# Weights laid out at launch, fewer weight transposes, no unread matmuls and new instruction orders in a four-layer kernel

### Which function is being tuned?

```python
# 1: state space, N = 64
A = -softplus(A_log)
B_t = x @ WB.T + bB                       # WB 64 x 256
Delta = softplus(x @ Wd.T + bd)           # Wd 1 x 256
dA = exp(A * Delta)
dB = (dA - 1) / (A + EPS) * B_t
Ct = concat([1, cumprod(dA, axis=1)[:, :-1]])
s = cumsum(dB / (Ct + EPS), axis=1)
Y = (Ct * Ct * s) @ Wo.T + bo             # Wo 256 x 64
# 2: linear with a rank-32 correction
Y = x @ W.T + b + (x @ V_r) @ C.T         # W 256 x 256
# 3: attention over the full width, 1024 x 1024 scores per batch
Q, K, V = x @ wq.T, x @ wk.T, x @ wv.T
out = softmax(Q @ K.T / 4) @ V
Y = out.transpose(0, 2, 1).reshape(B, S, D) @ wo.T
# 4: ternary MLP with a low-rank fast path, hidden 1024, rank 16
h = bitlinear(x, w_fc) + gate * (x @ v.T @ fast_b.T @ u.T)
Y = bitlinear(relu(h) ** 2, w_proj)
def bitlinear(x, w):
    scale = clip(mean(abs(w), axis=1), 1e-5)
    return x @ (clip(round(w / scale), -1, 1) * scale).T
```

### What does the change do?

- The program that launches the kernel writes the weights into eight contiguous arrays. W, wv, Wo, V_r, C and wo arrive already transposed, wo with its rows in the order in which the attention's output is read, and the rows are in the order of the partitions.
- All weights are loaded by one DMA each from SyncE's queue; ScalarE issued eight of the transfers before.
- The steps that transposed Wo, the rank factors, v and o are gone. The product of the rank factors stays on TensorE, two matmuls of 256 columns, and VectorE adds W to it while it takes the sums for the centring. The permutation of wo on VectorE is gone. wo's scale by 1 / (A + EPS) is one ScalarE operation in SBUF.
- The ten `l0_warm` steps are gone.
- All step lists are new. In the front VectorE now does `num`, `rden`, `z`, `s`, `w`, `xs` ahead of `fc_sign`, `scales` and `pr_sign`, and TensorE does `l0_out` ahead of the transposes of the MLP's weights. The loop and the last batch have the same steps as before, permuted.

```diff
 PE_FIRST = steps("""
-    ssm_T.0 wo_T.0 l0_warm.0 rank_T.0 lin.0 qk_v.0 o_T.0 l0_proj.0 u_T.0 l0_proj.1 l0_warm.1 l0_warm.2 v_T.0
-    big_T.0 l0_warm.3 u_fast.0 big_B.0 fc_T.0 fc_T.1 pr_T.0 l0_warm.4 pr_T.1 pr_scales.0 u_sum.0 l0_out.0
-    l0_out.1 h_T.0 l0_out.2 l0_warm.5 l0_warm.6 l0_out.3 l0_warm.7 f0_out.0 f0_out.1 f0_out.2 h_B.0 l0_warm.8
-    l0_warm.9 f0_out.3 G.0 G.1 V.0 V.1
+    ssm_T.0 lin.0 l0_proj.0 l0_proj.1 qk.0 u_T.0 v_T.0 big_T.0 u_fast.0 big_B.0 l0_out.0 l0_out.1 fc_T.0 fc_T.1
+    l0_out.2 pr_T.0 pr_T.1 pr_scales.0 l0_out.3 f0_out.0 u_sum.0 f0_out.1 h_T.0 f0_out.2 f0_out.3 h_B.0 G.0 G.1
+    V.0 V.1
 """)
 PE_STEPS = steps("""
-    scores.0 scores.1 scores.2 scores.3 pv.0 scores.4 pv.1 l0_proj.0 scores.5 l0_proj.1 scores.6 wo.0 scores.7
-    pv.2 pv.3 pv.4 wo.1 pv.5 l0_out.0 l0_out.1 wo.2 pv.6 l0_out.2 pv.7 l0_out.3 low.0 wo.3 f0_out.0 fc.0
-    f0_out.1 fc.1 fc.2 f0_out.2 low.1 fc.3 f0_out.3 fc.4 fc.5 fc.6 fc.7 proj.0 proj.1 proj.2 proj.3 G.0 G.1 V.0
-    V.1
+    scores.0 scores.1 scores.2 scores.3 pv.0 scores.4 pv.1 l0_proj.0 scores.5 wo.0 l0_proj.1 scores.6 pv.2 pv.3
+    pv.4 scores.7 wo.1 l0_out.0 l0_out.1 pv.5 l0_out.2 wo.2 pv.6 l0_out.3 pv.7 low.0 wo.3 f0_out.0 fc.0 fc.1
+    f0_out.1 fc.2 f0_out.2 low.1 f0_out.3 fc.3 fc.4 fc.5 fc.6 fc.7 proj.0 proj.1 proj.2 proj.3 G.0 G.1 V.0 V.1
 """)
 PE_LAST = steps("""
-    scores.0 scores.1 scores.2 scores.3 pv.0 scores.4 pv.1 scores.5 wo.0 pv.2 scores.6 pv.3 pv.4 wo.1 scores.7
+    scores.0 scores.1 scores.2 scores.3 pv.0 pv.1 scores.4 wo.0 pv.2 scores.5 scores.6 pv.3 pv.4 wo.1 scores.7
     pv.5 wo.2 pv.6 pv.7 low.0 wo.3 fc.0 fc.1 fc.2 low.1 fc.3 fc.4 fc.5 fc.6 fc.7 proj.0 proj.1 proj.2 proj.3
 """)
 ACT_FIRST = steps("""
...
 DVE_FIRST = steps("""
-    l0_stat.0 l0_stat.1 l0_stat.2 ssm_norm.0 l0_lo.0 take.0 l0_stat.3 A_coef.0 l0_lo.1 wo_center.0 l0_lo.2
-    w_lo.0 l0_lo.3 o_perm.0 v_norm.0 b_center.0 fc_scale.0 u_gate.0 lin_center.0 o_center.0 biggest.0 fc_sign.0
-    pr_scale.0 delta.0 big_diag.0 scales.0 cum.0 pr_sign.0 num.0 rden.0 z.0 s.0 w.0 xs.0 u_parts.0 h_bound.0
-    l0_res.0 v_parts.0 f0_stat.0 l0_res.1 f0_stat.1 f0_lo.0 l0_res.2 f0_stat.2 f0_lo.1 w_lo.1 h_one.0 f0_lo.2
-    l0_res.3 f0_stat.3 f0_res.0 f0_lo.3 a_stat.0 f0_res.1 a_stat.1 f0_res.2 a_lo.0 h_scale.0 a_stat.2 f0_res.3
-    a_stat.3 a_lo.1 a_lo.2 w_lo.2 a_lo.3 w_lo.3 w_lo.4 G.0 G.1 V.0 V.1
+    l0_stat.0 l0_stat.1 ssm_norm.0 l0_lo.0 l0_stat.2 l0_stat.3 A_coef.0 l0_lo.1 l0_lo.2 l0_lo.3 w_lo.0 take.0
+    lin_center.0 fc_scale.0 u_gate.0 wo_center.0 v_norm.0 b_center.0 pr_scale.0 o_center.0 delta.0 cum.0 num.0
+    biggest.0 rden.0 big_diag.0 z.0 s.0 w.0 xs.0 fc_sign.0 scales.0 l0_res.0 pr_sign.0 f0_stat.0 l0_res.1
+    f0_stat.1 l0_res.2 f0_lo.0 w_lo.1 f0_stat.2 f0_lo.1 u_parts.0 l0_res.3 f0_stat.3 f0_lo.2 f0_res.0 v_parts.0
+    w_lo.2 h_bound.0 f0_lo.3 a_stat.0 f0_res.1 h_one.0 a_stat.1 w_lo.3 a_lo.0 f0_res.2 a_stat.2 f0_res.3 a_lo.1
+    a_stat.3 a_lo.2 w_lo.4 a_lo.3 h_scale.0 G.0 G.1 V.0 V.1
...
+                for step_, o, i, s in (("w_ssm", m_in[:, :], ssm, "ssm"), ("w_wo", wo_ssm[:, :], wo_rows, "wo"),
+                                       ("w_small", s_in[:, :], small, "small"), ("w_lin", n_lin, lin, "lin"),
+                                       ("w_qk", xb[:, 0:4, :], qk, "qk"), ("w_vo", xb[:, 4:8, :], vo, "vo"),
+                                       ("w_fc", n_fc, fc, "fc"), ("w_pr", n_pr, pr_w, "pr")):
+                    if step == step_:
+                        sp.dma_start(o, i).then_inc(w_loaded[s], 16)
...
-                if step == "wo_T":
-
-                    pe.wait_ge(w_loaded["wo"], 64)
+                if step == "lin":
+
+                    pe.wait_ge(w_loaded["small"], 16)
                     bank = prep_bank(s)
                     for k in range(KD):
-                        last = pe.transpose(bank[0:N, 0, k * P:(k + 1) * P], n_wo[:, k, :], ident[:, :])
-                if step == "rank_T":
-
-                    pe.wait_ge(w_loaded["lin"], 64)
-                    bank = prep_bank(s)
-                    for k in range(KD):
-                        pe.transpose(bank[0:R, 0, k * P:(k + 1) * P], n_vr[:, k, :], ident[:, :])
-                        last = pe.transpose(bank[0:R, 1, k * P:(k + 1) * P], n_c[:, k, :], ident[:, :])
-                if step == "lin":
-
-                    bank = prep_bank(s)
-                    pe.wait_ge(prep_ev, PREP.index(("rank_T", 0)) + 1)
-                    for k in range(KD):
-                        for o in range(KD):
-                            dst = bank[:, 0, k * D + o * P:k * D + (o + 1) * P]
-                            pe.matmul(dst, n_lin[:, o, k * P:(k + 1) * P], ident[:, :], start=True, stop=False)
-                            last = pe.matmul(dst, vrT[:, k * P:(k + 1) * P], cT[:, o * P:(o + 1) * P], start=False,
-                                             stop=True)
-                if step == "qk_v":
-
-                    pe.wait_ge(w_loaded["qk"], 32)
-                    pe.wait_ge(w_loaded["v"], 16)
+                        last = pe.matmul(bank[:, 0, k * D:(k + 1) * D], vrT[:, k * P:(k + 1) * P], cT[:, :],
+                                         start=True, stop=True)
+                if step == "qk":
+
+                    pe.wait_ge(w_loaded["qk"], 16)
                     bank = prep_bank(s)
                     for k in range(KD):
                         for e in range(KD):
-                            pe.matmul(bank[:, 0, k * D:(k + 1) * D], n_q[:, e, k * P:(k + 1) * P], n_k[:, e, :],
-                                      start=(e == 0), stop=(e == KD - 1))
-                    for k in range(KD):
-                        for e in range(KD):
-                            last = pe.transpose(bank[:, 1, k * D + e * P:k * D + (e + 1) * P],
-                                                n_v[:, e, k * P:(k + 1) * P], ident[:, :])
-                if step == "o_T":
-
-                    pe.wait_ge(o_ready, KD)
-                    bank = prep_bank(s)
-                    for e in range(KD):
...
-                if step == "l0_warm":
-                    if j == 0:
-                        pe.wait_ge(ones_ready, 1)
-                    for i in range(8):
-                        pe.matmul(ps_T[:, 0, P:512], ones_row[:, :], ones_row[:, 0:1].broadcast_to([65, 384]),
-                                  start=True, stop=True)
...
-                if step == "wo_T":
+                if step == "wo_scale":
                     act.wait_ge(a_step, 5)
-                    prep_copy(s, lambda bank: [(wo_ssm[0:N, :], bank[0:N, 0, 0:D], al[0:N, 6:7])])
-                if step == "rank_T":
-                    prep_copy(s, lambda bank: [(vrT[:, :], bank[0:R, 0, 0:D], 1.0), (cT[:, :], bank[0:R, 1, 0:D], 1.0)])
+                    act.wait_ge(w_loaded["wo"], 16)
+                    act.activation(wo_ssm[0:N, :], wo_ssm[0:N, :], ACT.Copy, scale=al[0:N, 6:7]).then_inc(wo_scaled, 1)
...
-                    f, s, c, w = ((f_lin, lin_centered, 4, "lin") if step == "lin_center" else
-                                  (f_o, o_centered, 8, "o_T"))
-                    dve.wait_ge(prep_ev, PREP.index((w, 0)) + 1)
-                    dve.tensor_reduce(cm[:, c:c + 2], f, AX_X, ALU.add).then_inc(s, 1)
+                    f, s, c = (f_lin, lin_centered, 4) if step == "lin_center" else (f_o, o_centered, 8)
+                    if step == "lin_center":
+                        dve.wait_ge(prep_ev, PREP.index(("lin", 0)) + 1)
+                        dve.wait_ge(w_loaded["lin"], 16)
+                        for k in range(KD):
+                            last = dve.scalar_tensor_tensor(out=f[:, k, :], in0=f[:, k, :], scalar=1.0,
+                                                            in1=n_lin[:, k, :], op0=ALU.mult, op1=ALU.add,
+                                                            accum_out=cm[:, c + k:c + k + 1])
+                        last.then_inc(s, 1)
+                    else:
+                        dve.wait_ge(w_loaded["vo"], 16)
+                        dve.tensor_reduce(cm[:, c:c + 2], f, AX_X, ALU.add).then_inc(s, 1)
                     dve.wait_ge(s, 1)
...
-                if step == "o_perm":
-                    dve.wait_ge(w_loaded["o"], 16)
-                    for e in range(KD):
-                        for i in range(2):
-                            last = dve.tensor_copy(o_perm[:, e, i * P:(i + 1) * P].rearrange("p (c q) -> p c q", c=2),
-                                                   n_o[:, e, :].rearrange("p (q j c) -> p j c q", j=2, c=2)[:, i])
-                        last.then_inc(o_ready, 1)
...
+def rows(a):
+
+    import numpy as np
+    return np.ascontiguousarray(a.reshape(-1, P, a.shape[1]).transpose(1, 0, 2))
+
+
+def laid_out(i):
+
+    import numpy as np
+    f = np.float32
+    ssm = np.zeros((P, AT_U + 8 * R16), f)
+    ssm[0:N, 0:256], ssm[N:P, 0:256] = i["L0_attn_WB"], i["L0_attn_Wd"]
```

(89 more changed lines are left out.)

134 lines of the change are left out of this document (38 added, 96 removed).

### What does the profiler show before the change?

One profiled execution on the slowest core, in us unless ns is written; L12 is line 12 of the kernel. 1 busy time (PEld: TensorE's weight loads), 2 busy tenths in 40 slices (PEclk: granted clock), 3 DMA queues, 4 the chain that ended last, 5 costly groups with the idle time before them and its releaser, 6 DMA issues.

```text
span 550.1 us, 9313 instructions
## 1 busy us (share of the span) xinstructions
PE 484.6 (88%) x3046; PEld 319.1 (58%) x3046; DVE 425.5 (77%) x1015; ACT 348.2 (63%) x713; POOL 225.4 (41%) x380
## 2 busy tenths in 40 slices
...
GB/s 228 198 2 0 1 59 70 101 31 155 69 113 97 79 25 129 41 149 115 79 131 95 19 133 38 121 146 76 114 95 38 42 54 99 110 120 76 20 1 76
DMA packets 143869, 46.03 MB, mean 84 GB/s; under 512 B 138066, under 2 KB 140516, under 8 KB 143844
## 3 DMA queue, kind: packets, MB, share of 16 engines
...
## 4 chain that ended last, share of the span: by engine, by line
PE 49%; DVE 24%; ACT 11%; issue 7%; DMA 5%; POOL 2%; SPq 0%; POOLq 0%; DVEq 0%; ACTq 0%
PE ps_S L693 18%; PE ps_T L693 11%; PE ps_T L820 5%; PE ps_F L693 4%; DVE nmax L1506 4%; PE ps_T L824 3%; PE ps_F L761 3%; ACT r L1094 2%; DVE xn_f L1375 2%; DMA pT<-p_part 2%; DVE p_part L1491 2%; DVE r L1533 2%; PE ps_T L741 2%; DVE st_l L1346 2%; ACT pr L1084 2%
## 5 line engine op out<-in xcount | busy, mean ns | idle before, releaser
L693 PE MATMUL ps_S<-xT_a,gT 128*128 128x512 f16 x384 | 87.4, 379 | 2.6 <-ACT pr L1044 2.5
L693 PE MATMUL ps_S<-xT_b,t_fc 128*128 128x512 f16 x256 | 65.8, 379 | 7.4 <-ACT pr L1084 5.3
L693 PEld LDWEIGHTS ps_S<-xT_a,gT 128*128 128x128 f16 x384 | 36.3, 98 | 48.0 <-ACT pr L1044 7.2
L820 PE MATMUL ps_T<-vv,pT 128*128 128x256 f16 x512 | 61.3, 273 | 2.8 <-DVE xb L1392 2.5
L693 PE MATMUL ps_T<-t_pr,r 128*128 128x256 f16 x512 | 57.2, 273 | 0.3
L820 PEld LDWEIGHTS ps_T<-vv,pT 128*128 128x128 f16 x512 | 49.5, 98 | 13.3 <-DVE xb L1392 3.6
L693 PEld LDWEIGHTS ps_T<-t_pr,r 128*128 128x128 f16 x512 | 49.8, 98 | 7.9 <-DVE r L1533 1.1
L1044 ACT ACTIVATE pr<-ps_S,nmax,c_qk 128x1024 f32<-128x1024 f32 x32 | 38.4, 1201 | 18.6 <-DVE nmax L1509 16.3
L693 PEld LDWEIGHTS ps_S<-xT_b,t_fc 128*128 128x128 f16 x256 | 23.8, 97 | 38.4 <-ACT pr L1084 7.3
L1590 POOL TENSOR_TENSOR ve_ay<-power_ay,eps_ay 128x2 f32<-128x2 f32 x16 | 7.6, 477 | 92.3 <-ACT xn_b L966 92.3
L1506 DVE TENSOR_REDUCE nmax<-ps_S 128x1 f32<-128x1024 f32 x32 | 39.0, 1218 | 6.0 <-PE ps_S L693 5.8
...
## 6 DMA issues: line engine op xcount, KB each, us to landing
...
pT<-p_part SPq DMA_TRANSPOSE x64, 3.3
xT_f<-xn_f SPq DMA_TRANSPOSE x32, 3.1
...
```

What stands on the lines that cost most here:

```text
L693: last = pe.matmul(dst, lhsT, rhs, start=(n == 0), stop=(n == len(terms) - 1))
L820: pe.matmul(out, pT[:, j % 2, HI, q, :], vv[:, r, q, :], start=(q == 0 and r == HI), stop=False)
```

### What were the times without the change?

| | before |
|---|---|
| timed, median of 3 runs | 549.65 us |
| the profiled execution's own time | 551.93 us |
| its span on the core | 550.1 us |
| mean granted TensorE clock | 0.942 |
| PE busy | 484.6 us (88%) |
| DVE (VectorE) busy | 425.5 us (77%) |
| ACT (ScalarE) busy | 348.2 us (63%) |
| POOL (GpSimd) busy | 225.4 us (41%) |
| DMA moved | 46.03 MB |

### What did the forecast say?

The front, a chain alternating between VectorE and TensorE, was bounded by 14 + 63 + 5 us, first product at 82 us. Taking 10 to 11 us off, with the loop within 2 us, it predicted 539.0 us, range 531 to 546.

### What happened to the run time?

Faster: a run takes 1.2% less time than it did.

The changed kernel took 543.66 us (median of 4 runs, 541.45 to 544.3) against 549.48 us: ratio 0.9882, 95% interval 0.9849 to 0.9916. It is faster by 5.8 us. The profiled execution of it took 544.3 us.

What follows compares the result with a forecast made beforehand.

Steps and rivals of the forecast that it cites:

- The 4.4 us of the linear weight and the order should bring 3 to 4 us: Front: less float32 work for the linear weight, and the state-space chain ahead of the MLP signs, bring 3 to 4 us.
- Of the 10.24 us of unread matmuls 6 to 8 come back: Front, TensorE: removing the unread matmuls on the chain returns 6 to 8 of 10.24 us; the rest becomes VectorE waits.
- 10 to 11 us at the first product: Front: the first attention product, at 98.87 us before, starts 10 to 11 us earlier.
- its two terms: Front gains: 3 to 4 us from linear weight and order, 6 to 8 us from the unread matmuls.
- its 63 us of work: Front, VectorE: its busy time ahead of the first attention product, 63.22 us before, was claimed to stay at 63 us.
- The later loop I leave within 2 us either way: Behind the first attention product: same arithmetic in new orders, claimed to change the time by at most 2 us either way.
- The way to a slower kernel, a lower clock: Front through first scores: clock at 0.50 costs some 10 us, loop order 1 us per round; about 552 us; slower 0.04.

### Why was the prediction right, and where it was wrong?

The prediction was 539.0 us, between 531 and 546 us, and faster; the kernel took 543.66 us, ratio 0.9882 (0.9849 to 0.9916). The direction and the range held. Three of its steps did not.

**The main cause.** The stretch ahead of the first attention product became 12.75 us shorter (that product starts at 86.12 us instead of 98.87). Most of it, 8.1 us, came from the new layout with its loads in the new front order, because the state-space chain could start earlier; the rest came with the unread matmuls that are gone. All without the unread matmuls, and each in one profiled execution, the first product started at

| | front order of before | new front order |
|---|---|---|
| old layout, with transposes | 94.16 us | 94.12 us |
| new layout | 95.24 us | 86.07 us |

So taking out the unread matmuls accounts for 4.7 us (98.87 to 94.16), and the new layout in the new order for 8.1 us (94.12 to 86.07). With the loop lists of before, the kernels of the upper row took 547.72 us (ratio 0.9967) and 546.15 us (ratio 0.9949), and that at the lower right 538.14 us (ratio 0.9807). The lower left ran only with the new loop lists, 555.15 us, and with wq and wk and other weights arriving late in that mix. So it is shown that the order without the layout does not move the first product; it is not shown that the layout without the order could not, with load lists of its own.

The new order lets VectorE do the state-space chain, which ends in its result `xs`, ahead of the signs of the MLP weights. The new layout lets that chain start early: the product for the linear weight, float32 and 5.8 us long, stood on TensorE ahead of the first projection in the kernel before. With the old layout in the new order it stood ahead of a copy in ScalarE's list, with the last halves of x behind that copy. ScalarE waited 5.21 us for the product, VectorE 5.72 us behind it, and the first projection started at 24.61 us instead of 17.28. Between 12 us and `xs` VectorE waited 9.4 us in all there, and 2.2 us with the new layout; `xs` began at 48.19 and 39.06 us.

**"The 4.4 us of the linear weight and the order should bring 3 to 4 us": wrong, too small.** The sum took off the length of the matmuls that go and credited VectorE's wait for them only once. What counted was how early the chain behind them could start: `xs` is begun at 39.11 us instead of 54.26. Of these 15.2 us some 5.7 are only an exchange, since the signs of the MLP weights (3.25 and 2.47 us) now come behind `xs`: with the order alone `xs` began 5.8 us earlier and the first product did not move. Layout and order together moved the first product by 8.1 us (94.16 to 86.07) and the kernel by 9.6 us by the medians (547.72 to 538.14).

**"Of the 10.24 us of unread matmuls 6 to 8 come back": wrong for the kernel before.** Taken out of it alone they gave 4.7 us at the first product in the profiled execution and 2.0 us of the time (547.72 us against 549.68). Here time came back only as far as VectorE had waited for it: its waits behind those groups fell from 3.77, 2.69 and 3.31 us to 1.44, 0.67 and 1.91 us, 5.75 us in all, and a later wait took back 1.35 us (0.23 to 1.58). That the time fell by less goes with a lower granted clock: 0.932 to 0.940 in ten of the eleven executions, 0.940 to 0.955 in those of the kernel before. Put back into the changed kernel the unread matmuls cost 5.3 us (549.0 us against 543.66). They cost more once the rest of the front is shorter, so no single number for them holds.

**"10 to 11 us at the first product": nearly right,** 12.75 us, but partly by luck, as its two terms were off in opposite directions. It is by the same luck that the new front with the old loop lists, 538.14 us, came so near to 539.0. VectorE did not keep its 63 us of work either: it was busy for 59.08 us ahead of the first product.

**"The later loop I leave within 2 us either way": wrong, and the reason why 543.66 us is above 539.0.** The new loop and last-batch lists cost 5.5 us: with those of before under the same new front the kernel took 538.14 us, and rounds 2 and 3 took 112.30 and 112.34 us instead of 115.20 and 113.41. The work was the same. In both rounds of the changed kernel TensorE waited 1.4, 1.2 and 1.6 us in the same places, some 1.7 us more idle time in a round. In round 2 a stretch of lower granted clock followed, 0.90 from 260 to 265 us and 0.76 from 265 to 270, and TensorE was busy 1.21 us longer for the same matmuls; in round 3 the clock stayed at 1.00. Other kernels with these lists had rounds of 113.22 us at full clock and up to 116.77 us at 0.97. So the order costs about 1 us in a round by itself, and the lower clock up to 3.4 us more in some rounds. The guess that one late score tile was behind it was not borne out: with that tile's step moved forward on TensorE and VectorE alone, a new wait of 2.44 us for ScalarE arose, and the kernel took 554.82 us. Which steps of the lists cost the time, and why the clock fell in some rounds and not in others, is open.

**The way to a slower kernel, a lower clock:** it half came. The granted clock fell from 0.82 to 0.56 from 26 to 46.5 us, where TensorE was busy for 10.53 of 20.5 us and VectorE for 19.96; VectorE had next to no time to wait there, so I take the cost as small. From 46.5 to 78 us it rose from 0.50 to 0.64. Nor did the low clock reach further: the first 24 matmuls of the attention took 7.20 us instead of 7.78.

Two rules of the Trainium skill bear on this. The Trainium skill, "TensorE: Matmul & The Clock Gate", section "Architectural detail: the array is 16× 32×32, not 1× 128×128", has ScalarE and VectorE work strictly in the order of their queues; by that rule a copy that waits holds up all behind it, and ScalarE's wait of 5.21 us, with the halves of x behind it, agrees. The same page of the Trainium skill, section "What's actually happening", says that the array's clock is throttled by default and that activity releases it. In the kernel before TensorE was busy for 29.31 of the 31.5 us from 46.5 to 78 us, and the granted clock stayed at 0.50; by the profile's busy time that stretch does not agree, and the measurement decides.
